# Modulation chunks moved into the causal attention, two halves written out, and x of the second half loaded in the first half's last stage

**Profile.** One profiled execution on the slowest core, in us unless ns is written; L12 is line 12 of the kernel. 1 busy time (PEld: TensorE's weight loads), 2 busy tenths in 40 slices (PEclk: granted clock), 3 DMA queues, 4 the chain that ended last, 5 costly groups with the idle time before them and its releaser, 6 DMA issues. The chain is left out here.

```text
span 2280.6 us, 34057 instructions
## 1 busy us (share of the span) xinstructions
PE 2037.7 (89%) x11760; PEld 1631.8 (72%) x11760; DVE 1505.3 (66%) x3703; ACT 1055.0 (46%) x2426; POOL 1054.5 (46%) x818
## 2 busy tenths in 40 slices
PE   8389999999999998697946999999999999968897
PEld 1278888888888886376525888888888888845664
DVE  1666666666666666884865666666666666669476
ACT  1255555555555553433214555555555555533332
POOL 0354545455455553363126545545555554526331
PEclk9599999999999999798977999999999999979989
DMA  6300000010100001325330001010000100031461
GB/s 255 120 19 29 19 29 19 29 42 8 45 20 28 19 29 32 122 75 119 72 131 28 20 28 41 9 45 19 29 19 29 47 19 29 19 134 29 107 123 44
DMA packets 129763, 118.55 MB, mean 52 GB/s; under 512 B 43172, under 2 KB 95396, under 8 KB 128564
## 3 DMA queue, kind: packets, MB, share of 16 engines
q1 hardware_dynamic: 121332, 107.07, 16.0%
q10 hardware_dynamic: 8256, 9.25, 1.4%
HBM read 95.29 MB, written 16.81 MB: 49 GB/s over the span
## 5 line engine op out<-in xcount | busy, mean ns | idle before, releaser
L996 POOL TENSOR_TENSOR gqa_rot<-gqa_rot,consts 128x512 f32<-128x512 f32 x160 | 209.3, 1308 | 640.0 <-ACT gqa_rot L817 639.9
L833 ACT ACTIVATE gqa_prob<-gqa_prob,gqa_nmax 128x128 f32<-128x128 f32 (+3 forms) x512 | 281.9, 552 | 199.3 <-DVE gqa_nmax L918 199.3
L918 DVE CUSTOM_DVE_ANT_0 gqa_prob<-gqa_pS,consts 128x128 f32<-128x128 f32 (+3 forms) x512 | 220.3, 487 | 73.8 <-PE gqa_pS L717 72.9
L926 DVE TENSOR_TENSOR gqa_ptl<-gqa_pT,gqa_pth 128x384 fp32r<-128x384 f32 (+1 forms) x384 | 218.2, 596 | 31.7 <-ACT gqa_pth L843 27.2
L843 ACT CAST gqa_pth<-gqa_pT 128x384 fp32r<-128x384 f32 (+1 forms) x384 | 182.6, 511 | 94.4 <-PE gqa_pT L732 94.3
L999 POOL TENSOR_TENSOR gqa_full<-gqa_full,gqa_rot 128x512 f32<-128x512 f32 x160 | 206.8, 1292 | 12.5
L771 PE MATMUL gqa_pW<-woh,gqa_oh 128*128 128x512 f32 x504 | 202.7, 402 | 9.0 <-DVE y L943 9.0
L690 PE MATMUL gqa_pj<-first_hh,wqh 128*128 128x512 f32 x496 | 205.4, 414 | 0.0
L1008 POOL TENSOR_TENSOR gqa_ql<-gqa_full,gqa_qh 128x512 fp32r<-128x512 f32 x128 | 164.7, 1287 | 73.0 <-DVE gqa_qh L907 73.0
L771 PE MATMUL gqa_pW<-woh,gqa_ol 128*128 128x512 f32 x504 | 197.2, 391 | 0.0
L771 PE MATMUL gqa_pW<-wol,gqa_oh 128*128 128x512 f32 x504 | 196.5, 390 | 0.0
(11 more groups left out here) (256 smaller groups left out, 4903.1 us busy)
## 6 DMA issues: line engine op xcount, KB each, us to landing
raw_q<-in_wq SPq DMA_DIRECT2D x16, 1024.0 KB, 5.4
raw_o<-in_wo SPq DMA_DIRECT2D x16, 1024.0 KB, 5.2
mod_wm<-in_wmod SPq DMA_DIRECT2D x8, 1536.0 KB, 19.3
raw_kv<-in_wkv SPq DMA_DIRECT2D x16, 512.0 KB, 6.7
x<-in_x SPq DMA_DIRECT2D x4, 1024.0 KB, 6.4
vp<-mid_hf SPq DMA_DIRECT2D x64, 64.0 KB, 1.8
kp<-mid_hf SPq DMA_DIRECT2D x16, 256.0 KB, 2.3
qp<-mid_hf SPq DMA_DIRECT2D x16, 256.0 KB, 2.5
```

What stands on the lines that cost most here:

```text
L833: ins = nc.scalar.activation(p, p, ACT.Exp, scale=-1.0, bias=nmax[r][:, i:i + 1], accum_out=den[r][:, i:i + 1])
L918: nc.vector.tensor_tensor_reduce(prob[r][:, P_OFF[i]:P_OFF[i] + w], pS[s][:, c:c + w], held.mask[:, T - w:T], -1.0, LARGEST, ALU.add, ALU.min,
L926: nc.vector.tensor_tensor(ptl[:, c:c + w], pT[k % 2][:, 0:w], pth[:, c:c + w].bitcast(F32), ALU.subtract).then_inc(pt_lo, 1)
L996: nc.gpsimd.tensor_tensor(rot[r % 2][:], rot[r % 2][:], held.sinT, ALU.mult).then_inc(sined, 1)
```

**Timings so far.**

- median of 3 executions: 2282.35 us (2280.34 to 2285.14)
- profiled execution, own time: 2282.22 us
- span of the profile: 2280.6 us
- busy PE, PEld, DVE, ACT, POOL: 89%, 72%, 66%, 46%, 46%
- instructions: 34057
- granted TensorE clock, mean: 0.948
- DMA: 118.55 MB, mean 52 GB/s

**Computes.**

```python
x = L0_attn_x
mod = (_silu(L0_c) @ L0_wmod).reshape(L0_c.shape[0], 6, 1, -1)
sa, ca, ga, sb, cb, gb = (mod[:, 0], mod[:, 1], mod[:, 2], mod[:, 3], mod[:, 4], mod[:, 5])
ga = (2 * (ga >= 0) - 1) * jnp.maximum(jnp.abs(ga), 0.25)
gb = (2 * (gb >= 0) - 1) * jnp.maximum(jnp.abs(gb), 0.25)
h = _layernorm(x, axis=-1) * (1 + ca) + sa
x = x + ga * _L0_attn_ref(h, ...)     # causal, 32 heads of 128, 8 groups, rotary embedding
h = _layernorm(x, axis=-1) * (1 + cb) + sb
x = x + gb * _L0_ffn_ref(h, ...)      # product with sign(weight), times a row scale
mod = (_silu(L1_c) @ L1_wmod).reshape(L1_c.shape[0], 6, 1, -1)
...
x = x + ga * _L1_attn_ref(h, ...)     # attention over the 32 heads of each token, head size 16
h = _layernorm(x, axis=-1) * (1 + cb) + sb
x = x + gb * _L1_ffn_ref(h, ...)      # the best of 8 low-rank experts per token
```

**Change tried.** The stage that made all twelve vectors is gone, and so are the loop over the halves and the copy of columns: the two halves are written out, each with its own tensors. The first half's first stage makes only the two chunks that it needs, and loads x, these chunks, the tables and the first weights. A chunk's four products (one for each 128 rows of the matrix) go to four groups of 32 partitions of one PSUM bank, and a product with the 0/1 matrix `pick` adds the four up and turns them. The ten other chunks are made at the end of steps 55 to 63 of the first half's causal attention and in its drain. The row scale is made there too. In the first half's last stage the next x is loaded into `y`, and `x` and `y` change places for the second half. The first stage clears `y` on GpSimd, takes another order of splits, and in the second half normalises both sequences together. The last group's wrap-round load and split of weights are gone.

```diff
+LANES = 32
...
+    pick = np.arange(P)[:, None] % LANES == np.arange(B)[None, :]
+    parts = [cos, sin * sign, np.eye(P), np.zeros((P, T - P)), mask, ranks, pick]
...
-def stage_modulation(nc, held, a):
-
-
-    with Stage(nc, "mod") as st:
...
-                for l, m in enumerate((a["wmod0"], a["wmod1"])):
-                    for k in range(KT):
-                        sp_.dma_start(wm[l][:, k], m[k * P:(k + 1) * P, :]).then_inc(wm_in[l][k], 16)
-
-                sp_.wait_ge(gate_step, 5)
-                sp_.dma_start(a["gates"].rearrange("g b d -> b g d"), gate[:]).then_inc(rows_out, 16)
-                sp_.wait_ge(rows_out, 32)
...
-            @block.tensor
-            def _(pe):
-                pe.wait_ge(silu_done, 1)
-                for l in range(2):
-                    for k in range(KT):
-                        pe.wait_ge(wm_in[l][k], 16)
-                        for i in range(NCH):
-                            if l and k == 0:
-                                pe.wait_ge(row_out, i + 1)
-                            mm = pe.matmul(pr[i][:], silu[:, k, l * B:(l + 1) * B], wm[l][:, k, i * D:(i + 1) * D],
-                                           start=(k == 0), stop=(k == KT - 1))
-                            if k == KT - 1:
-                                mm.then_inc(row_full, 1)
...
+        POOL_PARTS = 3
+        if half == 0:
+            cT, ec = st.sb("cT", [P, KT, 2 * B]), st.sb("ec", [P, KT, 2 * B])
+            wm = [st.sb(f"wm{i}", [P, KT, D]) for i in range(2)]
+            pM = pT[HB * KT - 2:]
+            kept = [st.sb(f"kept{i}", [P, D]) for i in range(2)]
+            summed = pT[HB * KT - 3][:, 0:2 * KT * B].rearrange("p (i m b) -> p i m b", i=2, b=B)
+            c_in, ident_in, const_in = st.sem("c_in"), st.sem("ident_in"), st.sem("const_in")
+            x_in, wm_in = [st.sem(f"x_in{b}") for b in range(HB)], [st.sem(f"wm_in{i}") for i in range(2)]
+            c_exp, silu_step, silu_done = st.sem("c_exp"), st.sem("silu_step"), st.sem("silu_done")
+            mod_full, mod_kept, mod_summed, mod_done = (st.sem(n) for n in ("mod_full", "mod_kept", "mod_summed", "mod_done"))
+            silu_clear = st.sem("silu_clear")
+
+        def load_x(eng, b):
+            eng.dma_start(x[:, b * TT:(b + 1) * TT, :], a["x"][b * T:(b + 1) * T, :].rearrange("(j p) d -> p j d", p=P)).then_inc(x_in[b], 16)
+
...
+                if half == 0:
+                    for l, c in enumerate((a["c0T"], a["c1T"])):
+                        sp.dma_start(cT[:, :, l * B:(l + 1) * B], c.rearrange("(k p) b -> p k b", p=P)).then_inc(c_in, 16)
+                    load_x(sp, 0)
+                    for i in range(2):
+                        sp.dma_start(wm[i][:], a["wmod0"][:, i * D:(i + 1) * D].rearrange("(k p) n -> p k n", p=P)).then_inc(wm_in[i], 16)
+                    load_x(sp, 1)
+                    rest = slice(0, 2 * T)
+                    sp.dma_start(held.consts[:, rest], a["tables"][:, rest]).then_inc(const_in, 16)
+                    sp.wait_ge(const_in, 16)
...
+                if half == 0:
+                    nc.gpsimd.memset(held.silu[:], 0.0).then_inc(silu_clear, 1)
+                nc.gpsimd.memset(y[:], 0.0).then_inc(y_clear, 1)
+                def weight_los():
+                    for n, (what, i) in enumerate(FIRST_PARTS[:POOL_PARTS]):
                         pool.wait_ge(split_hi, n + 1)
                         weights.split_lo(what, i).then_inc(split_lo, 1)
...
+                if half:
+                    weight_los()
                 for k in range(KT):
                     pool.wait_ge(act_hi, k + 1)
                     nc.gpsimd.tensor_tensor(hl[:, k, 0:T], hf[:, k, :], hh[:, k, 0:T].bitcast(F32), ALU.subtract).then_inc(pool_lo, 1)
-                for k in range(2):
-                    pool.wait_ge(dve_hi, k + 1)
-                    nc.gpsimd.tensor_tensor(hl[:, k, T:2 * T], hf[:, KT + k, :], hh[:, k, T:2 * T].bitcast(F32),
-                                            ALU.subtract).then_inc(pool_lo, 1)
+                if half == 0:
+                    weight_los()
...
+                    normalise(0, 1)
+                    normalise(1, 1)
+                    dve.wait_ge(mod_summed, 2)
+                    for ci in range(2):
+                        nc.vector.tensor_scalar(held.modT[:, 0, ci], summed[:, ci], float(ci), None, ALU.add).then_inc(mod_done, 1)
+                else:
+                    normalise(0, HB)
+                for n in range(POOL_PARTS, len(FIRST_PARTS)):
+                    what, i = FIRST_PARTS[n]
+                    dve.wait_ge(split_hi, n + 1)
+                    weights.split_lo(what, i, nc.vector).then_inc(dve_split, 1)
                 for k in range(KT):
-                    dve.wait_ge(scaled, KT + k + 1)
-                    nc.vector.tensor_copy(hh[:, k, T:2 * T], hf[:, KT + k, :]).then_inc(dve_hi, 1)
-                for k in range(2, KT):
-                    dve.wait_ge(dve_hi, k + 1)
+                    dve.wait_ge(act_hi, KT + k + 1)
                     nc.vector.tensor_tensor(hl[:, k, T:2 * T], hf[:, KT + k, :], hh[:, k, T:2 * T].bitcast(F32),
                                             ALU.subtract).then_inc(dve_lo, 1)
...
+                if half == 0:
+                    pe.wait_ge(ident_in, 16)
+                    pe.wait_ge(silu_done, 1)
+                    for i in range(2):
+                        pe.wait_ge(wm_in[i], 16)
+                        for k in range(KT):
+                            mm = pe.matmul(pM[i][k * LANES:(k + 1) * LANES, :], held.silu[:, k, 0, :], wm[i][:, k, :], start=True, stop=True)
+                        mm.then_inc(mod_full, 1)
+                turn(0)
+                if half == 0:
+                    for i in range(2):
+                        pe.wait_ge(mod_kept, i + 1)
+                        for m in range(KT):
+                            mm = pe.matmul(summed[:, i, m], kept[i][:, m * P:(m + 1) * P], held.pick, start=True, stop=True)
+                        mm.then_inc(mod_summed, 1)
+                    pe.wait_ge(mod_done, 2)
+                turn(1)
+
             @block.scalar
             def _(act):
-                if weights:
-                    act.wait_ge(x_in[HB - 1], 16)
-                    weights.load_qkv(act, w_in, 0)
-                    weights.load_o(act, w_in, 0)
-                    act.wait_ge(w_in, 48)
+                if half == 0:
+                    ident = slice(2 * T, held.consts.shape[1])
+                    act.dma_start(held.consts[:, ident], a["tables"][:, ident]).then_inc(ident_in, 16)
+                    act.wait_ge(c_in, 32)
+                    nc.scalar.activation(ec[:], cT[:], ACT.Exp, scale=-1.0).then_inc(c_exp, 1)
+                    act.wait_ge(wm_in[0], 16)
+                weights.load_qkv(act, w_in, 0)
+
+                def weight_his():
+                    act.wait_ge(w_in, 32)
                     for what, i in FIRST_PARTS:
                         weights.split_hi(what, i).then_inc(split_hi, 1)
-                if ahead:
-                    ahead.load(act)
-                    for loaded in later:
-                        loaded.load(act)
-                    ahead.his(act)
+
+                if half:
+                    weight_his()
+                if half == 0:
+                    for i in range(2):
+                        act.wait_ge(mod_full, i + 1)
+                        nc.scalar.copy(kept[i][:], pM[i][:]).then_inc(mod_kept, 1)
                 for b in range(HB):
                     act.wait_ge(turned, b + 1)
+                    if half == 0 and b == 0:
+                        act.wait_ge(mod_done, 2)
                     for k in range(KT):
                         i = b * KT + k
...
+                                             bias=held.modh[:, 0, 0, k, b:b + 1],
+                                             scale=held.modh[:, 0, 1, k, b:b + 1]).then_inc(scaled, 1)
+                    for k in range(KT):
+                        act.wait_ge(scaled, b * KT + k + 1)
+                        nc.scalar.copy(hh[:, k, b * T:(b + 1) * T], hf[:, b * KT + k, :]).then_inc(act_hi, 1)
+                    if half == 0 and b == 0:
+                        weight_his()
...
-    for gr in range(GB):
+    for gr in range(GB - 1):
...
+LATER = [(0, 2), (0, 5), (1, 2), (1, 5), (0, 3), (0, 4), (1, 0), (1, 1), (1, 3), (1, 4)]
+NGATE = 4
+LATER_AT = 55
+STEP_OF = [0] * 4 + [n for n, step in enumerate(STEP_PROJ) for e in step]
...
+                wts.load_o(sp, wo_in, 0)
+                if later:
+                    sp.dma_start(sp_scale[:], a["scale_param"]).then_inc(sign_in, 16)
+                else:
+                    load_gates(sp, held, a, 0, half, gate_in)
...
+                sp.wait_ge(w_lo, last_split(("q", "kv"), GB - 1))
+                for j, (l, c) in enumerate(later):
+                    if j == 6:
+                        sp.wait_ge(w_lo, last_split(("o",), GB - 1))
```

(194 more changed lines are left out.)

325 lines of the change are left out of this document (109 added, 216 removed).

**After the run.** Faster: a run takes 2.5% less time than it did.

The kernel after takes 2224.92 us (median of 4 executions, 2223.2 to 2232.25) against 2282.96 us for the kernel before in the same comparison. The ratio is 0.9752, with a 95% interval of 0.9741 to 0.9763: 58 us faster. The prediction was 2228 us.

A forecast was written before the change was run, and what follows sets the result against it. TensorE was taken to set the pace only inside causal attention, the openings being chains of loads and VectorE, ScalarE and GpSimd work; 2282 - 61 + 20 - 16 + 3 = 2228 us, range 2213 to 2244.

The forecast's parts named there:

- The first opening: First half before causal attention: ten chunks fewer and early loads start attention near 43 us, not 104.28; minus 61.
- The steps of the estimate: First opening: x's second block lands near 20 us; normalisation, scaling and splits follow; attention starts near 43 us.
- The rival: Old front stage, rival of a follow-up run: cheaper products give the gain, 31 us, about 2252 us; no chance given.
- The moved chunks: First causal attention's last steps: ten chunks, each about 1 us products and 1 us sums; plus 20 with drain.
- The step that failed: Drain of first attention: last chunk's load starts only when the one before is used, 5.4 us; holds some 4 us.
- together plus 20: First causal attention: chunk products, small sums and drain hold in one term, with moves to the vector engine; plus 20.
- The second opening: Last store's issue to second attention: x already there, weights loaded at once, one barrier fewer; 45 to 29 us, minus 16.
- The early load of x: First half's last stage: 2 MB load ahead of the gathers in the same queue may delay its end; plus 3.
- The way to be slower: First attention: each chunk stalls TensorE for load and copies, 8 us; plus 80, about 2288 us; slower overall 0.02.

**Why the prediction was right, and where it missed.**

**The first opening, from the start to the first product of the causal attention, was forecast to shrink by 61 us and shrank by 61.7, and this is the main cause of the 58 us.** Before, twelve modulation chunks (512 by 512 pieces of the two matrices) stood in front of everything: 12 MB of matrices, the last landing 38 us in, and products until 53.7 us; the causal attention began at 104.3 us. Now two chunks stand there, overlapped with the loads and the norm of x, and it begins at 42.6 us. The steps of the estimate held too: x's second block landed at 18.8 us (forecast 20), and the start was forecast at 43. The rival, that cheaper products alone would do it, was tried in the old kernel: with the four products of a chunk side by side, still in front, and their sum left out, it took 2274.4 against 2282.2 us. The products were then held until 38.5 us by the last load. So at most some 8 us of the opening were product time that could be saved in place, and the rest came from not making ten chunks there and from running what is left beside the norm. The traces show where that rest lay. Before, the products ended at 53.7 us, vector work on the gates and columns followed until 63.1, x was loaded from 67.2, and the norm's first statistics came at 72.5 us; now x is there at 9.7 us, 62.8 us earlier. From the first statistics to the attention it took 31.7 us before and 32.9 us now, with the wait for x's second block in it. So the new order of norm and splits gave this opening nothing on balance: the gain lies in what stood ahead of the norm. How it divides between the moved loads, the moved vector work and the early load of x was not tried apart.

**The moved chunks, forecast to cost 20 us in the first causal attention, cost 19.9.** TensorE is the pace there: its busy time grew by 20.1 us. The price of one chunk was 1.0 us for the four products and 0.9 us for the sums, where 1 and 1 were forecast. With the four products one after the other the kernel took 2248.2 us instead of 2224.9, and the attention grew by another 25.9 us; in that run the 80 records kept TensorE busy for 36.2 us instead of 10.7, 3.4 times as long. The Trainium skill, "TensorEngine Tiling (Array Packing)", section "Performance Considerations", gives column tiling by four for a left-hand free dimension of 32 (here the 32 output rows) and, in its overview, up to four times the speed. The traces agree, somewhat short of that limit: 3.4 times.

**The step that failed: the load of the last chunk was to hold up the drain, the end of the first attention, by some 4 us.** That load was issued at 851.15 us, needs 5.1 us, and was first used at 857.19 us; no wait for it is in the trace. Meanwhile TensorE had output products to do and waited 2.05 us for an addition of the vector engine, behind the row scale's reduction of 2.27 us, which the change had also moved there; before, it waited 0.88 us for the same addition, so some 1.2 us were new. The forecast had charged 1 and 1 us per chunk and 4 for the drain, which is 24, and called it "together plus 20"; the chunks alone make 19 to 20. The total was close because the stall was small, not because it was sized well. That the reduction causes the longer wait is read from the order on the vector engine; a run without it was not made.

**The second opening, from the last store's issue of the first half to the first product of the second attention, was forecast to shrink by 16 us and shrank by 17.8 (45.0 to 27.2).** Two of its parts were tried. With x of the second half loaded at that half's start, as before, the kernel took 2235.7 instead of 2224.9 us and this opening took 38.5 us, 11.3 more: the vector engine waited 8.4 us for x, whose 2 MB share the DMA engines with 1.5 MB of weights. With only the loops of the old kernel written out, it took 2278.2 instead of 2282.2 us, and the opening shrank by 3.5 us. The two make 15, and some 3 us are left; but one was taken from the new kernel and the other given to the old, and they need not add up. The dropped copy stage, the norm of both sequences in one pass and the other order of splits were not tried. The traces say that they, or the weights now loaded at once and not behind the statistics, were worth something: from the norm's first statistics to the first product it took 31.8 us before, 27.3 with x loaded late and 24.3 in the kernel after.

**The early load of x was to delay the last stage by 3 us; it did not.** Middle and last stage of the first half took 259.5 us with the load and 260.1 us without it. The gathers queued behind it did land later (up to 7.3 us after issue, against 3.1 before and 3.3 without the load), but the first output product waited only 0.3 us for one: the product ahead of it on TensorE had ended just then.

**The way to be slower, that each of the ten chunks stalls TensorE for a load,** did not come: every load landed before its use. The longest wait of TensorE in that stretch, 2.05 us, was the addition in the drain.

**What to carry to other kernels.**

Here, work that was needed only by later stages stood before the first one and paid for its loads and its chain in full; moved into a stage that one engine saturates, it paid that engine's busy time and, as its loads landed before their use, little else that showed. So price such a move by that engine (here 1.9 us for each chunk), and make it cheap for that engine first: products with few output rows go to separate groups of output partitions. A load for the next pass belongs in the last stage of this one, wherever a buffer is free and the queue has room.

**What the runs showed of the hardware.**

Four products with 32 output rows each and 512 fp32 columns, written to four groups of 32 partitions of one PSUM bank, overlap well: eight records in 1.07 us, though one record alone is shown as 0.6 us, and 3.4 times faster than into one group. So the mean duration of a record does not tell the throughput; the group's busy time does.

With the hardware loop over the halves, and a loop of one pass inside it, written out, the old kernel's second opening was 3.5 us shorter and the kernel 4.0 us; the start of the first attention did not move (104.25 against 104.28 us), so the cost lay at the turn.

In the run that loaded x of the second half only at that half's start, single vector instructions on 128x8 elements took 1.13 and 1.18 us beside GpSimd's subtractions and 0.16 us as these ended:

```profile
1145.54 1.27 POOL L257 TENSOR_TENSOR wql<-raw_q,wqh 128x512 fp32r<-128x512 f32 x1
1145.70 1.13 DVE L357 TENSOR_SCALAR ln_var<-ln_mv 128x8 f32<-128x8 f32 x1
1146.77 1.26 POOL L257 TENSOR_TENSOR wkvl<-raw_kv,wkvh 128x512 fp32r<-128x512 f32 x1
1146.87 1.18 DVE L358 TENSOR_SCALAR ln_half_var<-ln_var 128x8 f32<-128x8 f32 x1
1147.97 0.16 DVE L359 TENSOR_SCALAR ln_step<-ln_var 128x8 int32<-128x8 int32 x1
```

Each of the two long ones ends where a GpSimd instruction ends. In the kernel after, where no GpSimd instruction ran beside them, the same two took 0.17 us each. The Trainium skill, "GPSIMD Engine Reference", section "1. Specifications", says that GpSimd's SBUF interfaces are shared with VectorE, with contention for instructions in a two-port mode or with two SBUF inputs. The rows agree in that the vector instructions end with GpSimd's; in which mode they ran the rows do not show.
